# TensorE's lookups of the next batch moved between the sums of the current batch, in three gather passes of a graph network

## What was changed

Visit b now begins with the sum of row 0 of batch b-1; lookups 0 and 1 of batch b follow, then the sum of row 1, lookups 2 and 3, and the sums of rows 2 and 3. The waits ahead of the lookups stand before lookup 0, and the bank of a row is worked out at its own sum and no longer for all four rows at once. The first visit (no sums) and the last (no lookups) are as they were.

```diff
+LOOK_UPS = ((0, 1), (2, 3), (), ())
...
-                    def look_up(b, s, found):
-
-                        if later(b, 2):
-                            pe.wait_ge(sem("joined"), at["joined"] + b - 1)
-                        pe.wait_ge(sem("onehot_turned"), at["onehot_turned"] + b + 1)
-                        for k in range(BATCH):
+                    def look_up(b, s, found, rows):
+
+                        for k in rows:
+                            if k == 0:
+                                if later(b, 2):
+                                    pe.wait_ge(sem("joined"), at["joined"] + b - 1)
+                                pe.wait_ge(sem("onehot_turned"), at["onehot_turned"] + b + 1)
                             last = pe.matmul(banks[:, 4 + s, k * n_values:(k + 1) * n_values], onehot_t[:, s, k * P:(k + 1) * P],
                                              values[:, bass.ds(found[k], 1), 0:n_values], start=True, stop=True)
-                        last.then_inc(sem("looked_up"), 1)
+                            if k == BATCH - 1:
+                                last.then_inc(sem("looked_up"), 1)
...
-                    def sum_rows(b, s, r, turn, found):
+                    def sum_row(b, s, r, turn, found, k):
                         cols, halves = (D, 1) if what == "norm" else (HALF, 2)
-                        bank_of = [nc.s_assert_within(pe.snap((w & 1) << 10), 0, 1024, skip_runtime_bounds_check_because="one bit") for w in found]
-                        for k in range(BATCH):
+                        bank = nc.s_assert_within(pe.snap((found[k] & 1) << 10), 0, 1024, skip_runtime_bounds_check_because="one bit")
...
                     def visit(b, s, r, turn):
                         found = windows_of(pe, b)
-                        if later(b, 1):
-                            look_up(b, s, found[BATCH:])
-                            sum_rows(b - 1, 1 - s, (r - 1) % 3, turn - (r == 0), found[:BATCH])
-                        else:
-                            look_up(b, s, found[:BATCH])
+                        if not later(b, 1):
+                            look_up(b, s, found[:BATCH], range(BATCH))
+                            return
+                        for k in range(BATCH):
+                            sum_row(b - 1, 1 - s, (r - 1) % 3, turn - (r == 0), found[:BATCH], k)
+                            look_up(b, s, found[BATCH:], LOOK_UPS[k])
```

More of the change, by code:

```diff
@@ new lines, in sum_row @@
+                        bank = nc.s_assert_within(pe.snap((found[k] & 1) << 10), 0, 1024, skip_runtime_bounds_check_because="one bit")
+                        if k % 2 == 0:
+                            pe.wait_ge(sem("sums_free"), found[k + 1] + (at["sums_free"] + 1))
+                            pe.sem_inc(sem("sum_begun"), 1)
+                        if what == "norm" and k == 0:
+                            for q in range(BATCH):
+                                pe.wait_ge(sem(f"gathered{r * BATCH + q}"), at[f"gathered{r * BATCH + q}"] + turn * 16 + 16)
@@ new lines, in sum_row @@
+                        pe.wait_ge(sem("weighted"), at["weighted"] + b * BATCH + k + 1)
+                        for x in range(halves):
+                            row = rows_g[:, r * BATCH + k, 0:D] if what == "norm" else rows_w[:, s, k, x * HALF:(x + 1) * HALF]
+                            last = pe.matmul(flat_banks[:, bass.ds(bank + 512 * x, cols)], onehot[:, s, k, :], row,
+                                             start=False, stop=True, skip_group_check=True)
+                        last.then_inc(sem("sum_ready"), 1)
```

## What the kernel has to compute

```python
# relational layer
msg = hw.reshape(N_REL * num_nodes, -1)[edge_type * num_nodes + src]
msg = msg * norm[:, None]                       # norm looked up by (edge_type, dst)
out = jax.ops.segment_sum(msg, dst, num_segments=num_nodes)
...
# attention layer
e = jax.nn.leaky_relu(al_src[src] + al_dst[dst], NEG_SLOPE)   # al_dst looked up by dst
ex = jnp.exp(e - emax[dst])
den = jax.ops.segment_sum(ex, dst, num_segments=n)
alpha = ex / (den[dst] + 1e-16)
out = jax.ops.segment_sum(h[src] * alpha[:, :, None], dst, num_segments=n)
```

## Baseline

| | before |
|---|---|
| median of 3 runs | 5519.47 us (5513.89 to 5520.09) |
| profiled execution, its own time | 5509.36 us |
| span of the profile | 5507.5 us |
| TensorE matmul busy | 3977.2 us (72%) |
| VectorE busy | 3584.7 us (65%) |
| GpSimd busy | 2465.0 us (45%) |
| chain that ended last, by engine | PE 61%, issue 18%, DVE 13%, ACT 5%, DMA 2% |
| granted TensorE clock, 3500 to 3600 us (`att8`) | 0.97 |
| granted TensorE clock, 1700 to 1800 us (`norm`) | 0.50 |

### Its profile

How to read it: one execution, slowest core, us unless ns; L and a number is a source line. 1 busy time by engine, 2 the same in 40 slices (tenths; PEclk the granted TensorE clock), 3 DMA queues, 4 the chain that set the end, 5 groups by cost and what they waited for, 6 DMA issues and landing times.

```text
span 5507.5 us, 100732 instructions
## 1 busy us (share of the span) xinstructions
PE 3977.2 (72%) x18840; PEld 2932.7 (53%) x18841; DVE 3584.7 (65%) x9165; ACT 936.5 (17%) x2494; POOL 2465.0 (45%) x2488
## 2 busy tenths in 40 slices
PE   6555557995555555496788888884788888884787
PEld 3321115864444444375566666664566666663787
DVE  8969995213444444524777777774577777777698
ACT  8702452021000000024000000002100000001554
POOL 0000000006777777500766667660476676662343
PEclk9979999995555555598999999997899999997899
DMA  2001236753333333272877777770577777772233
GB/s 59 2 2 49 92 115 250 283 201 77 78 77 76 76 77 76 52 277 82 239 222 224 224 222 224 224 202 29 171 227 223 224 223 224 223 223 75 104 130 103
DMA packets 329494, 820.44 MB, mean 149 GB/s; under 512 B 66784, under 2 KB 186544, under 8 KB 316593
## 3 DMA queue, kind: packets, MB, share of 16 engines
q0 software_dynamic: 155136, 489.97, 31.4%
q1 hardware_dynamic: 174257, 329.20, 18.0%
HBM read 748.34 MB, written 70.61 MB: 149 GB/s over the span
## 4 chain that ended last, share of the span: by engine, by line
PE 61%; issue 18%; DVE 13%; ACT 5%; DMA 2%; DVEq 1%; ACTq 0%; POOL 0%; SPq 0%; POOLq 0%
PE banks L1087 36%; PE banks L1069 8%; PE banks L964 7%; PE banks L1128 3%; PE banks L942 3%; DVE arena L1384 2%; DVE arena L1163 2%; DVE arena L1595 1%; DVE arena L1598 1%; DVE x_cur L1429 1%; ACT arena L688 1%; ACT arena L693 1%; DVE arena L1381 1%; PE banks L1042 1%; PE banks L859 1%
## 5 line engine op out<-in xcount | busy, mean ns | idle before, releaser
L1087 PE MATMUL banks<-arena 128*128 128x260 f32 (+1 forms) x8080 | 2004.3, 408 | 296.0 <-issue 279.4
L1087 PEld LDWEIGHTS banks<-arena 128*128 128x128 f32 x8080 | 1603.6, 221 | 533.4 <-issue 351.8
L641 POOL DMA_INDIRECT arena<-att_table,visit_src x1616 | 1528.0, 946 | 682.3 <-issue 399.5
L641 POOL DMA_INDIRECT arena<-rel_table,visit_rel_row x808 | 766.9, 949 | 1526.4 <-DVEq L1627 1258.9
L1682 DVE TENSOR_TENSOR arena<-arena,banks 128x1024 f32<-128x1024 f32 x808 | 949.9, 1217 | 42.2
L1069 PE MATMUL banks<-parts,arena 128*128 x2424 | 457.5, 195 | 555.3 <-issue 328.7
L1069 PEld LDWEIGHTS banks<-parts,arena 128*128 128x128 bf16 x2424 | 234.8, 99 | 924.3 <-issue 919.4
L1644 DVE TENSOR_REDUCE looked_up_values<-banks 128x64 f32<-128x192 f32 (+1 forms) x606 | 195.6, 323 | 689.6 <-PE banks L1069 689.6
L797 ACT ACTIVATE arena<-banks 128x260 f32 (+3 forms) x125 | 40.2, 363 | 3171.9 <-PE banks L1087 3171.9
L1670 DVE TENSOR_TENSOR arena<-banks,visit_dst 128x512 f32<-128x512 f32 x404 | 278.8, 690 | 246.4 <-PE banks L1087 246.4
L942 PE MATMUL banks<-arena 128*128 128x400 f16 x1184 | 280.0, 346 | 201.1 <-DVE arena L1384 114.2
(11 more groups left out here) (283 smaller groups left out, 3919.1 us busy)
## 6 DMA issues: line engine op xcount, KB each, us to landing
arena<-c_matrix SPq DMA_DIRECT2D x36, 3200.0 KB, 10.6
arena<-visit_rows SPq DMA_DIRECT2D x606, 128.0 KB, 3.3
arena<-c_matrix SPq DMA_DIRECT2D x28, 1600.0 KB, 7.0
c_matrix<-arena SPq DMA_DIRECT2D x200, 200.0 KB, 1.9
arena<-att_table,visit_src POOLq DMA_INDIRECT x1616, 3.9
rel_table<-arena SPq DMA_DIRECT2D x26, 512.0 KB, 2.7
att_table<-arena SPq DMA_DIRECT2D x52, 256.0 KB, 2.0
arena<-rel_table,visit_rel_row POOLq DMA_INDIRECT x808, 2.5
```

Of the source, the lines that this page charges most:

```text
L641: pool.indirect_dma_start(rows_g[:, n % ROW_SLOTS, 0:cols], None, table, bass.IndirectOffsetOnAxis(ap=index[:, n:n + 1], axis=0)).then_inc ...
L1087: last = pe.matmul(flat_banks[:, bass.ds(bank_of[k] + 512 * x, cols)], onehot[:, s, k, :], row, start=False, stop=True, skip_group_check=True)
```

## Expected

TensorE was taken to set the attention visit's 5.34 us; falling to 5.13 us, near the gathers' limit, it would save 0.21 us in each of 404 visits, 85 us, giving 5435 us, range 5380 to 5570 us.

## Measured

The kernel now needs 0.86% more time.

The changed kernel takes 5566.62 us (median of 4 runs, 5564.06 to 5574.72) where the kernel before takes 5519.78 us (median of 4 runs with those timed beside it). The ratio is 1.0086, 95% interval [1.0069, 1.0104]: 46.8 us slower, where 5435 us and a faster kernel had been forecast.

The account below looks back on a forecast made before the run.

Parts of the forecast that it names:

- the ring: Attention visit: two row sums 1.88, four lookups 0.8 to 1.24, weighing 2.23, handoffs about 0.1, together 5.0 to 5.45 us.
- The failed step: Attention visit: addresses prepared behind a 0.94 us row sum remove part of the 1.24 us lookups' gaps and 0.4 us issue.
- the gathers' limit: Attention and relational passes: a gather every 1.25 us (0.95 busy, 0.30 idle) allows 5.0 us a visit.
- the "issue" gaps: Attention visit: 0.4 us of issue before the next sums, and gaps in the 1.24 us of lookups, should partly vanish.
- handoffs: Attention visit: passing from one step of the ring to the next, about 0.1 us together.
- strongest way to a slower kernel: Attention visits: lookups keep 1.24 us, first sum waits for weighing; 0.11 us more in 404 visits, about 5564 us; slower 0.27.
- The relational pass: Its 202 visits of about 5.1 us wait on issue too, but stand at the gather limit of 5.0; nothing counted.

## Review

### Why the prediction was wrong

The kernel became slower by 46.8 us (5566.62 us against 5519.78, ratio 1.0086) for one reason that is shown, and it could not become faster for another. Both concern a visit, the loop's work on one batch of four rows (0 to 3); an attention visit took 5.34 us before. A join is the instruction with which VectorE takes up a batch's four lookups.

**Main cause: the lookups now stand in a ring with VectorE's weighing.** In the old order the four lookups come first in a visit, and the rows that VectorE weighs with them are needed only a visit later. In the changed order the last two lookups stand behind two row sums, in mid-visit, and the first sum of the next visit waits for the first weighed pair. That is a ring of steps, each of which waits for the one before: 2.90 us from row 0 to the join, 2.27 to the end of the first weighing, 0.27 to row 0 again, 5.44 us against a visit of 5.34. The 0.10 us in 404 visits are 40 us, most of the 46.8; the two attention passes, 27.1 and 27.4 us longer in the profiled executions, hold all of the loss.

Four runs show it. With the weighing cut to single rows (first row ready after 0.68 us instead of 1.22) and TensorE's order as changed, the kernel took 5517.82 us, ratio 1.0022 to the kernel before on the same chip; the same cut in the old order moved nothing (5505.24 us, 0.9998). With all four lookups behind the first row's sum, which takes a row's sum out of the ring, the loss was gone (5507.14 us, 1.0001). With the last lookup one row later the loss was twelve times as large (6076.47 us, 1.1033).

**The failed step: that a row's sum hides the preparation of the lookups and so shortens the visit.** The forecast said that TensorE's sequencer (the part that reads its instructions and works out their addresses) can prepare the lookups' addresses while TensorE sums a row, so that gaps would vanish and a visit would fall to 5.13 us, near the gathers' limit of 5.0. It read the "issue" gaps (0.4 us before the sums, parts of the 1.24 us of lookups) as time that other work could cover. But the sequencer was already the limit. An attention visit keeps it at work (addresses, waits, the list of windows) for all of its 5.34 us: no pause between two of its records is longer than 0.15 us. The array runs behind it, and only in the 3.77 us of sums does it look full. A second load of the list of windows in each attention visit made the old order slower by 0.65 us a visit (5770.42 us) and the changed order with row-by-row weighing by 0.67 (5790.8 us). In the sequencer's own records that load takes 0.65 us, so the added work was paid in full in either order. Moving lookups between sums takes away no instruction of the sequencer (44 to 46 records a visit, before and after), so the visit without the ring stays where it was. The distances from join to join between 2700 and 3600 us of each run have a median of 5.35 us in the old order, 5.35 with all lookups behind row 0 and 5.36 with row-by-row weighing, against 5.47 in the changed kernel.

The Trainium skill, "Advanced Engine Details and Errata", section "Sequencer Loop", says that the sequencer reads one instruction after the other, queues those for the engine and runs control instructions itself in microcode; other engine instructions, it adds, can be read and queued while microcode runs. The trace agrees with the first part: the register work of sums, list and lookups comes one piece after the other from 3609.5 to 3614.3 us, the list's load among it. Whether engine instructions are queued beside it, no run here shows.

**The second step that failed: the size of the ring.** The forecast named the ring, put it at 5.0 to 5.45 us and took 5.13; it measured 5.44. Term by term, in the visit after the change:

| | forecast, us | measured, us |
|---|---|---|
| two row sums | 1.88 | 1.98 |
| four lookups | 0.8 to 1.24 | 0.92 |
| weighing, from the join on | 2.23 | 2.27 |
| handoffs | 0.1 | 0.27 |

The lookups did draw together, from 1.24 us to 0.92, much as forecast, and with that the other forecast terms give just 5.13. What was mis-sized is the rest: 0.10 us of sums, 0.04 of weighing and above all the handoffs. The one before row 0 alone takes 0.27 us, with the sequencer's last address work in it, since the wait for the weighing stands ahead of that work in the program.

The forecast's strongest way to a slower kernel, a ring of 5.45 us and 5564 us in all, with a chance of 0.27 for every slower outcome, came out in its mechanism and almost to the number. The number is in part luck: its condition was that the lookups keep their 1.24 us, and they did not.

**The relational pass** was counted as unchanged, and it is: 1034.9 us from first to last lookup before, 1034.4 after. The wait for the weighing appears there too (172.6 us in 164 waits between 1300 and 2300 us, none before), but it did not lengthen the pass. That its limit is the gathers, as the forecast said, fits with GpSimd's 781 gathers in those 1000 us before the change, which start 1.25 us apart in the median, but it was not tested.

**What stays open.** Row-by-row weighing in the changed order leaves 0.22% (12 us). By the profiled executions the two attention passes lose 7.8 and 7.0 us there; about half of that, 4.2 and 3.5 us, stands in their first ten visits, and the rest is 0.02 us a visit. With all lookups behind row 0 most of it is not there, so it may go with the two separate pairs of lookups; no run tells more.

### What to carry to other kernels

Before moving work into an engine's gaps, ask what makes the gap: if it is marked "issue" and the engine's sequencer does register work for dynamic addresses all through the visit, do not count on reordering to fill it: here it bought nothing. Fewer sequencer instructions would be the thing to try; no run here tried it. One cheap test comes first: double a piece of the sequencer's work and see whether the time grows by all of it. And a producer that is moved later in a loop must be followed round to where its result comes back: compare that ring (here 5.44 us) with the old period (5.34 us), and count the wait and the address work behind it.

### What the hardware showed that was not expected

Loading one packed value from SBUF into TensorE's registers took 0.30 us, and a second such load, with the register work that goes with it, made every attention visit 0.65 us longer, although TensorE's array showed no idle time beside the first one in the old order. The array showed no gap after its sums (the lookups began with the sums' end, no idle time marked) and was still bound by its sequencer. The sequencer had got ahead by about 2 us during the sums (last sum's address at 3611.3, the array done with the sums at about 3613.4) and spent that lead on the list and the lookups' addresses to the last tenth of a microsecond. And a wait in the view of waits can name the wrong engine: with row-by-row weighing it still showed 58.3 us of waits for VectorE in 1000 us, when in one visit VectorE had been done with the first row for 0.8 us before its sum began (a median of 0.78 us from 2700 to 3600 us) and the sequencer was the last to be ready.
